# Mixing Fourier modes by three real products instead of four

### What is the reference?

```python
x = x + _L0_conv_ref(_gn(x), ...)
x = x + _L1_conv_ref(_gn(x), kernel, conv_w, conv_b)

def _L1_conv_ref(x, kernel, conv_w, conv_b):
    kmax = kernel.shape[-1]                       # 16; kernel is complex64, 32 x 32 x 16 x 16
    x_ft = jnp.fft.rfftn(x, axes=(1, 2))
    x_low = x_ft[:, :kmax, :kmax, :]
    filt_low = jnp.einsum('bijc,coij->bijo', x_low, kernel)
    ...
    x_filt = jnp.fft.irfftn(x_filt_ft, axes=(1, 2))
    x_conv = jnp.einsum('bhwc,co->bhwo', x, conv_w) + conv_b
    return jax.nn.gelu(x_filt + x_conv)
```

### Which lines change?

The complex product is made of three real products: with k_sum = k_re + k_im, the real part is S(x_re k_re) - S(x_im k_im), and the imaginary part is S((x_re + x_im) k_sum) - S(x_re k_re) + S(-x_im k_im), where S sums over input channels. `k_sum` takes the place of the fourth product and is made on VectorE in rounds 24 to 31 of the second stage, once ScalarE has copied that round's part; ScalarE now copies the two parts in two instructions of 512 columns. In the tail VectorE makes three products, and adds the first half of the channels onto the second for `mac2` (one piece) and `mac3` (two pieces). PE sums 32 chunks of `mac1`, 16 of `mac2` and 16 of `mac3` into three banks. Both parts of `filt` are now combined on VectorE.

```diff
--- before.py
+++ after.py
@@ -192,7 +192,7 @@
         MAC = AB * C * C
         k_both = store[:, 0:2 * MAC]
         k_re, k_im = store[:, 0:MAC], store[:, MAC:2 * MAC]
-        mac4 = store[:, 2 * MAC:3 * MAC]
+        k_sum = store[:, 2 * MAC:3 * MAC]
         end_at = 3 * MAC
         nend = sum(END_WIDTHS)
         endc = store[:, end_at:end_at + nend]
@@ -221,7 +221,7 @@
         xmode = scratch(C * AB * 2)
         filt = scratch(C * AB * 2)
         filt_t = scratch(C * AB * 2).rearrange("p (h n) -> p h n", h=2)
-        xneg = scratch(C * AB)
+        xneg, xsum, filt_im = (scratch(C * AB) for _ in range(3))
 
         out_sb = mac3[:, 0:FEAT].rearrange("p (g m) -> p g m", g=SG)
         z_sum = mac3[:, FEAT:2 * FEAT].rearrange("p (b a n) -> p b a n", b=2, a=2)
@@ -251,11 +251,11 @@
         v_row, v_col, v_bias = sem("v_row"), sem("v_col"), sem("v_bias")
         ln_centred, ln_scaled, ln_done, o_ready = sem("ln_centred"), sem("ln_scaled"), sem("ln_done"), sem("o_ready")
         o_hi_ready, o_lo_ready = sem("o_hi_ready"), sem("o_lo_ready")
-        end_in, k_in, k_copied = sem("end_in"), sem("k_in"), sem("k_copied")
+        end_in, k_in, k_copied, k_summed = sem("end_in"), sem("k_in"), sem("k_copied"), sem("k_summed")
         stored = sem("stored")
         tail = {n: sem(f"tail_{n}") for n in (
             "x1", "xg_dve", "xg_act", "xp", "grid", "tw", "tw_sum", "modes", "xw", "cT", "cTs", "mac",
-            "mac_sum", "filt", "fT", "fTs", "e", "eprod", "zsum", "sum", "gelu", "out")}
+            "mac_part", "mac_sum", "filt_part", "filt", "fT", "fTs", "e", "eprod", "zsum", "sum", "gelu", "out")}
 
 
         GN_STEPS, GN_SUM, GN_VAR = 11, 4, 5
@@ -264,7 +264,7 @@
         GN2 = DVE_VAR + 6
         ACT_LN, ACT_LN2 = 2, 3
         END_LOADS = 3
-        K_PART = 2 * MAC // (DIM - K_AT)
+        K_PART = MAC // (DIM - K_AT)
         X_TURN = (1, 2, 3, 4)
         GRID, MODES_BANK = (4, 5, 6), 7
 
@@ -336,7 +336,7 @@
             for g in range(SG - 1):
                 pool.wait_ge(tail["eprod"], g + 1)
                 need(pool, tail["sum"], g - 1)
-                pool.wait_ge(tail["mac_sum"], 1)
+                pool.wait_ge(tail["mac_sum"], 3)
                 nc.gpsimd.tensor_tensor(z_sum[:, g % 2, 0, :], e_prod[:, g % 2, 0, :], e_prod[:, g % 2, 1, :], ALU.subtract)
                 nc.gpsimd.tensor_tensor(z_sum[:, g % 2, 1, :], e_prod[:, g % 2, 2, :], e_prod[:, g % 2, 3, :], ALU.add
                                         ).then_inc(tail["zsum"], 1)
@@ -512,7 +512,8 @@
                 v_part(d)
 
                 part = bass.ts(d - K_AT, K_PART)
-                s_.activation(k_both[PIX:2 * PIX, part], k_both[0:PIX, part], ACT.Copy).then_inc(k_copied, 1)
+                s_.activation(k_re[PIX:2 * PIX, part], k_re[0:PIX, part], ACT.Copy)
+                s_.activation(k_im[PIX:2 * PIX, part], k_im[0:PIX, part], ACT.Copy).then_inc(k_copied, 1)
                 o_part(d)
             o_high(DIM - 1, subs_before(O_LAST))
             for u in range(SUBS):
@@ -533,10 +534,6 @@
             for g in range(SG):
                 act.wait_ge(tail["cT"], g + 1)
                 s_.activation(xg_t[g][:, :], bank[5 + g % 2][:, :], ACT.Copy).then_inc(tail["cTs"], 1)
-            by_fold = lambda a: a.rearrange("p (f o) -> p f o", f=AB)
-            act.wait_ge(tail["mac_sum"], 2)
-            s_.activation(filt.rearrange("p (o f r) -> p f o r", o=C, f=AB)[:, :, :, 1], by_fold(bank[6][:, 0:128]),
-                          ACT.Copy).then_inc(tail["filt"], 1)
             act.wait_ge(tail["fT"], 1)
             s_.activation(filt_t, bank[5][:, 0:256].rearrange("p (h n) -> p h n", h=2), ACT.Copy).then_inc(tail["fTs"], 1)
             for g in range(SG):
@@ -789,11 +786,21 @@
                         times_v(d)
 
             o_part(1)
-            with dve.Fori(2, DIM) as d:
+            def v_part(d):
                 for u in range(SUBS):
                     split(v_tile(d), u)
                     if u == 4:
                         o_low(d - 1)
+
+            with dve.Fori(2, K_AT) as d:
+                v_part(d)
+                o_part(d)
+            with dve.Fori(K_AT, DIM) as d:
+                v_part(d)
+
+                dve.wait_ge(k_copied, d - K_AT + 1)
+                part = bass.ts(d - K_AT, K_PART)
+                v.tensor_tensor(k_sum[:, part], k_re[:, part], k_im[:, part], ALU.add).then_inc(k_summed, 1)
                 o_part(d)
             o_low(DIM - 1)
             for u in range(SUBS):
@@ -825,19 +832,43 @@
                             mode_w.unsqueeze(1).to_broadcast([128, C, 2 * AB]), ALU.mult).then_inc(tail["xw"], 1)
             dve.wait_ge(tail["xw"], 1)
             xm = xmode.rearrange("p (n r) -> p n r", r=2)
-            v.tensor_scalar(xneg, xm[:, :, 1], -1.0, None, ALU.mult).then_inc(tail["xw"], 1)
+            v.tensor_scalar(xneg, xm[:, :, 1], -1.0, None, ALU.mult)
+            v.tensor_tensor(xsum, xm[:, :, 0], xm[:, :, 1], ALU.add).then_inc(tail["xw"], 1)
             dve.wait_ge(tail["xw"], 2)
+            dve.wait_ge(k_summed, DIM - K_AT)
 
             half = C * AB // 2
-            for dst, k, x_at in ((mac1, k_re, xm[:, :, 0:1]), (mac2, k_im, xneg.unsqueeze(2)),
-                                 (mac3, k_re, xm[:, :, 1:2]), (mac4, k_im, xm[:, :, 0:1])):
+
+            def products(dst, k, x_at, ready):
                 for h in range(2):
                     part = slice(h * half, (h + 1) * half)
                     v.tensor_tensor(of_mac(dst)[:, part], of_mac(k)[:, part],
-                                    x_at.to_broadcast([128, C * AB, C])[:, part], ALU.mult).then_inc(tail["mac"], 1)
-            dve.wait_ge(tail["mac_sum"], 1)
-            v.tensor_copy(filt.rearrange("p (o f r) -> p f o r", o=C, f=AB)[:, :, :, 0],
-                          bank[4][:, 0:128].rearrange("p (f o) -> p f o", f=AB)).then_inc(tail["filt"], 1)
+                                    x_at.to_broadcast([128, C * AB, C])[:, part], ALU.mult).then_inc(ready, 1)
+
+            def fold_halves(dst, pieces, products_before):
+                dve.wait_ge(tail["mac_part"], products_before)
+                n = MAC // 2 // pieces
+                for i in range(pieces):
+                    a, b = dst[:, n * i:n * i + n], dst[:, MAC // 2 + n * i:MAC // 2 + n * i + n]
+                    v.tensor_tensor(b, b, a, ALU.add).then_inc(tail["mac"], 1)
+
+            products(mac1, k_re, xm[:, :, 0:1], tail["mac"])
+            products(mac2, k_im, xneg.unsqueeze(2), tail["mac_part"])
+            fold_halves(mac2, 1, 2)
+            products(mac3, k_sum, xsum.unsqueeze(2), tail["mac_part"])
+            fold_halves(mac3, 2, 4)
+
+            by_fold = lambda a: a.rearrange("p (f o) -> p f o", f=AB)
+            filt_of = filt.rearrange("p (o f r) -> p f o r", o=C, f=AB)
+            s_re, s_im, s_both = (bank[n][:, 0:C * AB] for n in (4, 6, MODES_BANK))
+            dve.wait_ge(tail["mac_sum"], 2)
+            v.tensor_copy(filt_im, s_im).then_inc(tail["filt_part"], 1)
+            dve.wait_ge(tail["filt_part"], 1)
+            v.tensor_tensor(filt_of[:, :, :, 0], by_fold(s_re), by_fold(filt_im), ALU.add).then_inc(tail["filt"], 1)
+            v.tensor_tensor(filt_im, filt_im, s_re, ALU.subtract).then_inc(tail["filt_part"], 1)
+            dve.wait_ge(tail["filt_part"], 2)
+            dve.wait_ge(tail["mac_sum"], 3)
+            v.tensor_tensor(filt_of[:, :, :, 1], by_fold(s_both), by_fold(filt_im), ALU.add).then_inc(tail["filt"], 1)
 
             chunked = lambda a: a.rearrange("p (q o s) -> p q o s", q=NQ, s=QP)
 
@@ -1057,14 +1088,17 @@
                     conv_turn(g + 1)
                 conv(g)
 
-            for i, mac in enumerate((mac1, mac2, mac3, mac4)):
-                for c in range(C):
-                    if c % (C // 2) == 0:
-                        pe.wait_ge(tail["mac"], 2 * i + c // (C // 2) + 1)
-                    last = t_.matmul(bank[4 + 2 * (i // 2)][:, 0:128], ident, mac[:, bass.ts(c, 128)],
-                                     start=(i % 2 == 0 and c == 0), stop=(i % 2 == 1 and c == C - 1))
-                if i % 2 == 1:
-                    last.then_inc(tail["mac_sum"], 1)
+            def channel_sum(dst, mac, first, pieces, ready):
+                n = (C - first) // pieces
+                for c in range(first, C):
+                    if (c - first) % n == 0:
+                        pe.wait_ge(tail["mac"], ready + (c - first) // n)
+                    last = t_.matmul(bank[dst][:, 0:128], ident, mac[:, bass.ts(c, 128)], start=(c == first), stop=(c == C - 1))
+                last.then_inc(tail["mac_sum"], 1)
+
+            channel_sum(4, mac1, 0, 2, 1)
+            channel_sum(6, mac2, C // 2, 1, 3)
+            channel_sum(MODES_BANK, mac3, C // 2, 2, 4)
             pe.wait_ge(tail["filt"], 2)
             for h in range(2):
                 last = t_.transpose(bank[5][:, 128 * h:128 * h + 128], filt[:, 128 * h:128 * h + 128], ident)
```

### What does the profiler show before the change?

The page is one execution under the profiler, slowest core; times in us unless marked ns, Lnnn a source line. Parts: engine busy times, 40 slices in busy tenths (PEclk is TensorE's granted clock), DMA queues, the critical chain, the costliest instruction groups (busy, mean ns, idle before and its releaser), DMA issues.

```text
span 1760.5 us, 23926 instructions
## 1 busy us (share of the span) xinstructions
PE 1677.5 (95%) x7286; PEld 1310.9 (74%) x7286; DVE 1521.1 (86%) x1580; ACT 1239.1 (70%) x1384; POOL 18.8 (1%) x26
## 2 busy tenths in 40 slices
PE   2999999999999999999989999999999998999988
PEld 2777777777777777777757777777777776777676
DVE  7888888888888888888888999999999987998673
ACT  4877777777777777777656777777777767777521
POOL 0000000000000000000000000000000000000021
PEclk9999999999999999999989999999999998999889
DMA  4988888888888888888858999999999999999600
GB/s 188 362 319 313 332 313 314 326 321 310 322 325 313 317 331 310 315 328 313 307 193 328 358 351 352 356 358 352 356 360 355 359 334 360 353 346 352 245 1 25
DMA packets 75268, 544.51 MB, mean 309 GB/s; under 512 B 8370, under 2 KB 8499, under 8 KB 9396
## 3 DMA queue, kind: packets, MB, share of 16 engines
q1 hardware_dynamic: 74964, 543.02, 82.9%
q10 hardware_dynamic: 288, 1.28, 0.2%
HBM read 543.22 MB, written 1.05 MB: 309 GB/s over the span
## 4 chain that ended last, share of the span: by engine, by line
PE 58%; DMA 19%; DVE 11%; issue 6%; ACT 5%; DVEq 0%; POOL 0%; SPq 0%; ACTq 0%; POOLq 0%
PE bank L897 16%; PE bank L899 15%; PE bank L898 15%; DMA ring<-in_L_conv_Wo 9%; DMA ring<-in_L_conv_Wv 9%; DVE w_lo L641 7%; ACT w_hi L356 4%; PE bank L927 2%; PE bank L916 2%; PE bank L932 2%; PE bank L922 2%; PE bank L933 2%; PE bank L1064 1%; DVE prod_re L752 1%; DVE prod_im L648 1%
## 5 line engine op out<-in xcount | busy, mean ns | idle before, releaser
L641 DVE TENSOR_TENSOR w_lo<-ring,w_hi 128x1024 fp32r<-128x1024 f32 x1024 | 1212.8, 1221 | 159.3 <-ACT w_hi L356 152.8
L356 ACT ACTIVATE w_hi<-ring 128x1024 fp32r<-128x1024 f32 x1024 | 1049.8, 1054 | 374.0 <-PE bank L899 211.8
L897 PE MATMUL bank<-w_hi,x_hi 128*128 128x512 f32 x1536 | 650.8, 424 | 20.1 <-DVE w_lo L641 19.7
L899 PE MATMUL bank<-w_hi,x_lo 128*128 128x512 f32 x1536 | 603.7, 393 | 0.0
L898 PE MATMUL bank<-w_lo,x_hi 128*128 128x512 f32 x1536 | 603.4, 393 | 0.0
L897 PEld LDWEIGHTS bank<-w_hi,x_hi 128*128 128x128 f32 x1536 | 290.6, 189 | 110.7 <-DVE w_lo L641 45.4
L898 PEld LDWEIGHTS bank<-w_lo,x_hi 128*128 128x128 f32 x1536 | 291.0, 189 | 78.2 <-issue 23.0
L899 PEld LDWEIGHTS bank<-w_hi,x_lo 128*128 128x128 f32 x1536 | 290.3, 189 | 62.9
L897 PE MATMUL bank<-w_hi,o_hi 128*128 128x512 f32 x512 | 212.4, 415 | 13.5 <-DVE w_lo L641 12.7
L898 PE MATMUL bank<-w_lo,o_hi 128*128 128x512 f32 x512 | 202.0, 395 | 0.0
L899 PE MATMUL bank<-w_hi,o_lo 128*128 128x512 f32 x512 | 202.0, 394 | 0.0
(11 more groups left out here) (139 smaller groups left out, 754.9 us busy)
## 6 DMA issues: line engine op xcount, KB each, us to landing
ring<-in_L_conv_Wq SPq DMA_DIRECT2D x128, 1024.0 KB, 4.8
ring<-in_L_conv_Wk SPq DMA_DIRECT2D x128, 1024.0 KB, 4.9
ring<-in_L_conv_Wv SPq DMA_DIRECT2D x128, 1024.0 KB, 7.2
ring<-in_L_conv_Wo SPq DMA_DIRECT2D x128, 1024.0 KB, 7.2
store<-in_L_conv_kernel SPq DMA_DIRECT2D x1, 2048.0 KB, 19.1
store<-in_end_const SPq DMA_DIRECT2D x1, 1556.0 KB
store<-in_x SPq DMA_DIRECT2D x2, 512.0 KB, 7.4
store<-in_L_conv_bo ACTq DMA_DIRECT2D x1, 1024.0 KB, 9.4
```

Of the source, the lines that this page charges most:

```text
L356: s_.activation(w_hi[:, u % SPLITS, :], ring[:, slot, bass.ts(u % 2, SUB * 512)], ACT.Copy).then_inc(hi_done, 1)
L641: v.tensor_tensor(w_lo[:, u % SPLITS, :], ring[:, u // 2, bass.ts(u % 2, SUB * 512)], w_hi[:, u % SPLITS, :].bitcast(f32), ALU.subtract).t ...
L897: t_.matmul(acc, a_hi, hi, start=start, stop=False)
L899: last = t_.matmul(acc, a_lo, hi, start=False, stop=stop)
```

### How fast was the old version?

| what | before |
|---|---|
| median of 3 runs | 1760.9 us (1757.22 to 1762.01) |
| the profiled execution, its time | 1762.3 us |
| the profiled execution, its span | 1760.5 us |
| PE busy | 1677.5 us (95%) |
| VectorE busy | 1521.1 us (86%) |
| ScalarE busy | 1239.1 us (70%) |
| GpSimd busy | 18.8 us (1%) |
| DMA | 544.51 MB, mean 309 GB/s |
| span from the last weight matmul's end (1675.04 us) | 85.5 us |

### What did the forecast say?

The prediction took PE's sum over channels to bound the tail's stage, with everything to the kernel's end behind it. Its terms gave 1760.9 - 14.3 + 0.6 = 1747.2 us, with a range of 1743.5 to 1751.5 us.

### Faster or slower?

Faster: a run takes 1.0% less time than it did.

| | kernel before | changed kernel |
|---|---|---|
| median, first comparison | 1761.45 us (1757.22 to 1768.24, 4 runs) | 1744.63 us (1739.39 to 1746.59, 4 runs) |
| ratio, first comparison | | 0.9896, 95% interval 0.9858 to 0.9935 |
| median, second comparison | 1756.9 us (23 runs) | 1741.54 us (1738.4 to 1743.63, 5 runs) |
| ratio, second comparison | | 0.9909, 95% interval 0.9895 to 0.9923 |
| profiled execution, span | 1760.5 us | 1743.9 us |

The change makes the kernel faster by about 1%. As times, the first ratio is 18.3 us of 1760.9 (interval 11.4 to 25.0 us), the second 16.0 us of 1756.9 (13.5 to 18.4 us). Of the 16.6 us between the two spans, 14.5 us lie in the tail (85.5 to 71.0). PE was busy 18 us less, about 14 us of it by the shorter sum, and VectorE 6 us more: a part of the work went to an engine that had room for it.

The account below looks back on a forecast made before the run.

Parts of the forecast that it names:

- The tail's term: In the tail, PE sums 64 chunks in place of 128, so half of its sum goes: 14.3 us less.
- The step that VectorE's eight products become about eight pieces of the same length: In the tail, VectorE's six products, one full fold and two half folds take 18.5 us from about 1701, ahead of PE.
- The last fold: In the tail, VectorE's second fold for `mac3`, forecast to end near 1719.5 us, so that PE never waits long.
- That one chunk is two records: In PE's sum in the tail, one chunk is two records of L1064, and 64 chunks took 14.31 us.
- The second stage's term: In the second stage's eight rounds, 5.5 us of adds fall into VectorE's 9.3 us of waits, costing 0.6 us.
- The strongest case against: Copy wait and add delay all eight second-stage rounds, and late tail folds leave a third of PE's gain: 1770 us; slower 0.02.
- The step that failed: Outside the tail and the second stage's eight rounds, the forecast counted no change from the kernel before's 1760.9 us.

### Why was the prediction right in its mechanism and too narrow in its range?

The main cause of the gain is PE's sum over the channels, which has half as many chunks. By the chain of waits 64 chunks take 14.31 us, the kernel before had 128 of them in a row on the path to the end, and the changed one has 64. Up to the start of that sum the tail took 33.1 us before and 32.9 us after, and from its end to the end of the kernel 23.7 us in both, so nearly all of the gain lies in the sum. The tail, from the last weight matmul to the end, took 85.4 to 85.8 us in three traces with the old tail and 70.9 to 71.6 us in four with the new one: 14.4 us by the means. With the tail's part of the change alone the kernel was 14.6 us faster (12.3 to 16.9); with the second stage's part alone it was level (ratio 0.9995, interval 0.9976 to 1.0013). Without the folds, at 96 chunks, the tail took 78.5 us.

Point by point:

- The tail's term was 14.3 us, half of PE's sum, because VectorE would stay ahead of PE. Measured 14.4 us. The step that VectorE's eight products become about eight pieces of the same length held too: in the changed kernel PE ran through without a wait, and VectorE waited 2.61 us for PE at the end. The last fold was forecast near 1719.5 us; it ended at 1716.87 us in a trace whose modes were ready 2.39 us earlier, which is 1719.3 on the time scale of the kernel before.
- That one chunk is two records stood in the trace. Each record is 0.112 us of the chain, 0.2236 us for one chunk. The Trainium skill ("FP8 and Floating Point Precision", section "TensorE Precision Notes") says that true float32 takes four passes through the array, and ("TensorE: Matmul & The Clock Gate", section "Wait — 56ns, not 53.3ns?") that matmuls of 128 columns (bf16 there) at the full clock follow each other by about 56 ns. Four of these are 224 ns, and the trace agrees.
- The second stage's term was 0.6 us, because the eight adds for `k_sum` (5.5 us) would fall into VectorE's waits for ScalarE, 9.3 us in seven rounds. That held in part. Where VectorE waits right behind ScalarE's copy of the coefficients, a timeline shows 0.76 us without the add and none with it. But only 4.2 us of the waits in all eight rounds stand at that place, so 9.3 us was too much room, and over 166 us of these rounds the wait for ScalarE fell by 2.9 us by the means of three traces without and four with the add. ScalarE's copy in two pieces is busy 1.25 us a round in place of 1.06. The first and the last copy stand 166.1 to 166.2 us apart in three traces without the add and 167.4 to 169.7 us in four with it, 2.3 us more by the means. A part of that comes back outside the copies: from the load of the coefficients to the end of the weights the means are 236.3 and 237.6 us, 1.3 us more, with single traces from 234.4 to 240.7. With this part of the change alone the kernel took between 4.2 us less and 2.3 us more than before. So the term was too small, 1.3 to 2.3 us in place of 0.6, or is not resolved. With the add made twice the copies stood 168.2 us apart, so between the copies it is not the add's busy time; the copy in two pieces and the new wait for it were not told apart.
- The strongest case against, a hold-up of 14 us in the second stage and a tail whose folds come late, did not come: the second stage paid at most a few us, and PE never waited for a fold.
- The step that failed is that the sum put everything outside these two places at nothing. It took the 1760.9 us of the kernel before as known, took off 14.3 and added 0.6, and left 3.7 us of room below (1743.5 to 1747.2 us). The measured gain was 18.3 us by the ratio, 1742.6 us on the same base, which is 4.6 us under the sum and below the low end; the median of the four runs, 1744.63 us, lies within the range. A second comparison gave 16.0 us (13.5 to 18.4). The two terms themselves measure 14.4 us less 1.3, so 13.1 us, near the 13.7 of the sum. What the runs showed in place of the nothing: the rounds of the second stage ahead of the load of the coefficients, which the change does not touch, took 517.1 to 526.8 us over eight traces, and 526.8 and 523.1 us for the same program. In the first pair of profiles 4.5 of the 16.6 us between the spans lie there, and the first trace of the kernel before was the slowest of the eight there. The 1760.9 us came from three runs that spread over 4.8 us; in all comparisons the kernel before ran from 1746.85 to 1768.24 us.

How much of the 3 to 5 us beyond 13.1 us is real, and its cause, stay open. The interval of the first comparison (11.4 to 25.0 us) holds 13.1 us, that of the second begins 0.4 us above it. No trace shows a place where the new kernel's code gains it. What the first pair of profiles shows beyond the tail, 2.1 us (from 1675.04 to 1672.93 at the end of the weights), is 4.5 us won ahead of the load of the coefficients, where the code is the same, 0.4 us lost from there to the first copy, 1.9 us lost between the copies, and 0.1 us after them; and a second trace of the kernel before ended its weights at 1669.8 us, earlier than both traces of the changed one. Against mere chance stands that the three traces with the old tail are the three longest of the eight ahead of that load (523.1 to 526.8 us against 517.1 to 522.8). No run tells the two apart.

### What carries over to other kernels?

A reduction by matmuls with the identity costs PE one full chunk for each slice summed (0.2236 us for 128 columns of float32 here); where such a sum is alone on the path and another engine finishes early, give that engine the first halving, in pieces no larger than what PE needs to keep going. Counted from the stage's own records in the chain, the gain was good to 0.1 us here. For the whole kernel's time, the range must be as wide as the spread of the stages that nobody touched, and three runs don't show that spread.

Work moved into a stream of rounds can be cheap where the engine has waits next to it: eight adds of 5.5 us in all cost 1.3 to 2.3 us here by the means of a few traces, which is within their spread. Count the gap in every round and not only in one, as it was missing in two of eight, and measure the whole stretch around it: 2.3 us between the first and the last copy were 1.3 us from the load to the end of the weights.

### What did the runs show of the hardware?

TensorE's granted clock at the end of the weights differs from run to run of the same code, and moved the time by 2.9 us in the pair shown here. The table of stretches (us, busy time and records of each engine, then PEclk, DMA share, GB/s) of the changed kernel's first profile:

```profile
1640.00:1660.00 20.00, 16.57 (x58) 11.87 (x58) 16.73 (x16) 11.50 (x13) 0.00 (x0) 0.83 0.72 292
1660.00:1670.00 10.00, 10.00 (x25) 5.99 (x24) 0.00 (x0) 0.00 (x0) 0.00 (x0) 0.66 0.00 0
```

And of its second profile:

```profile
1640.00:1660.00 20.00, 16.39 (x62) 11.55 (x61) 16.92 (x17) 12.18 (x14) 0.00 (x0) 0.91 0.73 298
1660.00:1670.00 10.00, 10.00 (x34) 7.19 (x33) 0.34 (x1) 0.00 (x0) 0.00 (x0) 0.83 0.00 0
```

These are the last weight matmuls, after PE had waited some of the time (16.57 us busy of 20). The means 0.66 and 0.83 are stretches partly at 1.2 and partly at 2.4 GHz. The chain of the first profile shows the step itself (start, us, what):

```profile
1667.30 0.43 PE bank L929
1667.72 0.40 PE bank L930
1668.13 0.24 PE bank L928
```

From the last copy of the modes to the first statistic (1632.7 to 1673.0, 1633.1 to 1670.5), the first took 40.3 us and the second 37.4 us, 2.9 us less for the same instructions. From 1640 us on the first chain has 23 weight matmuls of over 0.4 us and the second 16, at 0.43 in place of 0.23 us, which is 1.4 us; the eight bias matmuls amid them took 4.99 and 3.62 us, another 1.4 us. The new and the old tail both begin behind this stretch, so it is part of the spread of the whole kernel and no part of the gain. The Trainium skill ("TensorE: Matmul & The Clock Gate", Part 1) says that the gate has the two ratios of half and full, that activity releases it, and that a kernel's cold start varies from run to run; these rows agree with the two levels, and the variation that they show stands at the end of the weights, some 1650 us into the kernel.
